# Row loads of layer 1's dense blocks: four blocks per load, three buffers, asked for two groups ahead

**Profiler page.** The page is one execution under the profiler, slowest core; times in us unless marked ns, Lnnn a source line. Parts: engine busy times, 40 slices in busy tenths (PEclk is TensorE's granted clock), DMA queues, the critical chain, the costliest instruction groups (busy, mean ns, idle before and its releaser), DMA issues.

```text
span 4137.7 us, 69393 instructions
## 1 busy us (share of the span) xinstructions
PE 3474.9 (84%) x21075; PEld 2983.4 (72%) x21076; DVE 2408.6 (58%) x9512; ACT 828.9 (20%) x2926; POOL 2718.4 (66%) x2860
## 2 busy tenths in 40 slices
PE   6868878877778787877799999998999989988985
PEld 6656676766666676776688787777777877877774
DVE  6768828854647456333466666666656665565652
ACT  4400000000000000000132232232223222222221
POOL 3167757775757677677666666666666677777761
PEclk9879989998989899876798898999888898898886
DMA  6355565565565554653455555555445455554441
GB/s 157 101 128 149 150 205 149 149 183 161 172 181 166 170 167 137 192 153 112 119 152 150 150 156 155 153 153 155 139 140 146 140 164 153 158 151 132 133 121 52
DMA packets 437633, 615.68 MB, mean 149 GB/s; under 512 B 72707, under 2 KB 346614, under 8 KB 437257
## 3 DMA queue, kind: packets, MB, share of 16 engines
q0 software_dynamic: 134208, 366.66, 31.7%
q1 hardware_dynamic: 295870, 239.48, 18.7%
q10 hardware_dynamic: 7178, 5.02, 0.5%
HBM read 482.98 MB, written 127.89 MB: 148 GB/s over the span
## 4 chain that ended last, share of the span: by engine, by line
PE 41%; DVE 17%; POOL 15%; issue 11%; DMA 10%; ACT 2%; SPq 2%; DVEq 2%; ACTq 0%; POOLq 0%
POOL msg L768 14%; PE part L1254 10%; PE psY L1407 7%; DMA old<-ytab 6%; PE psY L1405 4%; PE psD L1396 3%; PE psY L1321 3%; PE psY L1313 3%; DVE sel L1724 3%; PE psG L1204 2%; PE psD L1254 2%; PE psT L1417 2%; DVE wbuf L1931 2%; DMA msg<-ytab,srcT 1%; DVEq L497 1%
## 5 line engine op out<-in xcount | busy, mean ns | idle before, releaser
L768 POOL DMA_INDIRECT msg<-ytab,srcT x2600 | 2480.9, 954 | 1178.6 <-issue 745.9
L1254 PE MATMUL part<-sel,msg 128*128 128x96 f32 x7808 | 1076.9, 297 | 100.5 <-DMA msg<-ytab,srcT 100.3
L1254 PEld LDWEIGHTS part<-sel,msg 128*128 128x128 f32 x7808 | 1044.5, 214 | 115.7 <-DMA msg<-ytab,srcT 74.4
L1724 DVE TENSOR_SCALAR sel<-iota,relT,ewT 128x96 f32<-128x96 f32 x2600 | 703.9, 350 | 1.9 <-ACT accbuf L879 1.2
L1733 DVE TENSOR_TENSOR accbuf<-accbuf,part 128x192 f32 x488 | 171.7, 352 | 573.4 <-PE part L1254 508.3
L1313 PE MATMUL psY<-wbuf 128*128 128x196 f32 x1072 | 290.7, 375 | 119.1 <-DVE wbuf L1931 79.9
L1254 PE MATMUL psD<-sel,msg 128*128 128x96 f32 x2592 | 346.3, 292 | 36.1 <-DMA msg<-ytab,srcT 35.9
L1254 PEld LDWEIGHTS psD<-sel,msg 128*128 128x128 f32 x2592 | 338.7, 209 | 43.0 <-DMA msg<-ytab,srcT 41.2
L1407 PE MATMUL psY<-wbuf,new 128*128 128x256 f32 x1080 | 363.2, 466 | 0.0
L1313 PEld LDWEIGHTS psY<-wbuf 128*128 128x128 f32 x1072 | 167.7, 194 | 209.5 <-DVE wbuf L1925 169.1
L1321 PE MATMUL psY<-wbuf,old 128*128 128x128 f32 x1176 | 205.2, 328 | 127.6 <-DMA old<-ytab 127.0
(11 more groups left out here) (285 smaller groups left out, 4053.5 us busy)
## 6 DMA issues: line engine op xcount, KB each, us to landing
msg<-ytab,srcT POOLq DMA_INDIRECT x2600
old<-ytab SPq DMA_DIRECT2D x294, 128.0 KB
ytile<-new SPq DMA_DIRECT2D x270, 128.0 KB
ytile<-gb SPq DMA_DIRECT2D x66, 512.0 KB
new<-ytab SPq DMA_DIRECT2D x196, 128.0 KB
amat<-wbuf SPq DMA_DIRECT2D x72, 256.0 KB
ytab<-xS SPq DMA_DIRECT2D x99, 128.0 KB, 2.0
ytab<-msg SPq DMA_DIRECT2D x98, 128.0 KB, 1.8
```

What stands on the lines that cost most here:

```text
L768: pool.indirect_dma_start(msg[:, r * GT + j, :], None, ytab[q >= NG1], bass.IndirectOffsetOnAxis(ap=srcT[:, g * GT + j:g * GT + j + 1].bit ...
L1254: m = pe.matmul(slot[:, h * W:(h + 1) * W], msg[:, tile0 + j, h * P:(h + 1) * P], sel[:, sel0 + j, :], start=(j == 0), stop=(j == GT - 1))
L1724: t = v.tensor_scalar(sel[:, r * GT + j, :], iota[:, 0:W], relT[:, g * GT + j:g * GT + j + 1], ewT[:, g * GT + j:g * GT + j + 1], ALU.is_e ...
```

**Timings so far.**

| | before |
|---|---|
| median of 3 runs | 4135.73 us (4120.77 to 4141.99) |
| profiled execution: time / span | 4139.56 us / 4137.7 us |
| PE, PEld busy | 84%, 72% |
| DVE, ACT, POOL busy | 58%, 20%, 66% |
| mean granted TensorE clock | 0.876 |
| DMA | 615.68 MB, mean 149 GB/s |
| chain that ended last, `DMA old<-ytab` | 6% of the span |

**Task.**

```python
def _gcn_conv(x, src, dst, ew, W, b, n_nodes):
    xW = x @ W
    deg = jax.ops.segment_sum(ew, dst, num_segments=n_nodes) + 1.0
    dinv = jnp.where(deg > 0, jax.lax.rsqrt(deg), 0.0)
    norm = dinv[src] * ew * dinv[dst]
    agg = jax.ops.segment_sum(norm[:, None] * xW[src], dst, num_segments=n_nodes)
    agg = agg + (dinv * dinv)[:, None] * xW
    return agg + b
...
h1 = jax.nn.relu(_gcn_conv(x, src, dst, edge_weight, W1, b1, n))
h2 = jax.nn.relu(_gcn_conv(h1, src, dst, edge_weight, W2, b2, n))
...
x = x + gnn(_layernorm(x), edge_index, edge_weight, W1, b1, W2, b2)
x = x + moe(_layernorm(x)[None], router_w, w1, b1, w2, b2)[0]
```

**Modification.** One load brings the rows of up to four blocks (512 KB, one of 13 a stretch, the last with one block), into one of three buffers of four blocks (`new`, unused in layer 1, in place of four one-block pieces of `work`). The load for group n is put in the program where group n - 2 falls in the slots, and ahead of all matrix stores of its slot; it waits for the blocks of the load three before. The matrix stores keep their place and size. All of `work` is cleared at the start in place of three elevenths of it.

```diff
--- before.py
+++ after.py
@@ -61,7 +61,8 @@
 HB = NB // PIECES
 KW = WT * HB
 HOT = 4
-TB = 4
+TB = 3
+AHEAD = 2
 FINAL = 1
 SHORT = R * (NI - 1) + FINAL - (NG - GD)
 PER = [R - 1] * SHORT + [R] * (NI - 1 - SHORT) + [FINAL]
@@ -120,6 +121,8 @@
 
 TILE, TILE_AT, BLOCK_AT, SUM_AT = dense_places()
 CHUNKS = -(-HB // BLOCKS)
+QUAD_AT = [BLOCK_AT[c * HB + b] for c in range(PH * PIECES) for b in range(0, HB, BLOCKS)]
+QUADS = len(QUAD_AT)
 BLOCKS1 = PH * PIECES * HB
 PASSES = -(-PH // 2)
 STEPS2 = PASSES * NB
@@ -219,10 +222,8 @@
     aggS = tile(KD * P).rearrange("p (k n) -> p k n", k=KD)
     assert at2[0] == 11 * D
     hS2 = work[:, 8 * D:10 * D]
-    rows_in = [x2, free, hS2[:, 0:D], hS2[:, D:2 * D]]
     low_t, key_t = work[:, 5 * D:5 * D + ND], [work[:, 8 * D - ND:8 * D], past]
     assert 2 * ND <= 3 * D
-    assert len(rows_in) == TB
     at2[0] = 0
 
     def row(words):
@@ -296,6 +297,7 @@
     ysb = [new[:, (5 + u) * D:(6 + u) * D] for u in range(2)]
     got = [[new[:, (7 + 2 * u + c) * D:(8 + 2 * u + c) * D] for c in range(2)] for u in range(2)]
     x22 = new[:, 11 * D:12 * D]
+    rows_in = [new[:, (3 + u * BLOCKS) * D:(3 + (u + 1) * BLOCKS) * D].rearrange("p (r n) -> p r n", r=BLOCKS) for u in range(TB)]
     rows2 = [new[:, (12 + u) * D:(13 + u) * D] for u in range(2)]
     mats2 = [new[:, (14 + u) * D:(15 + u) * D] for u in range(2)]
 
@@ -551,7 +553,19 @@
     def landed2(j):
 
         r = j % 2
-        return 16 * (len(range(r, BLOCKS1, TB)) + 2 * (j // 2 + 1))
+        return 16 * (len(range(r, QUADS, TB)) + 2 * (j // 2 + 1))
+
+    def quad_of(j):
+
+        return j // HB * CHUNKS + j % HB // BLOCKS
+
+    def blocks_of(u):
+
+        return min(BLOCKS, HB - u % CHUNKS * BLOCKS)
+
+    def blocks_through(u):
+
+        return u // CHUNKS * HB + min(HB, (u % CHUNKS + 1) * BLOCKS)
 
     def uses(k):
 
@@ -625,17 +639,17 @@
             load_x2(s)
             store_out(s)
 
-        def load_rows(j):
-            wait(sp, s_block, j - TB + 1)
-            b = j % NB
-            sp.dma_start(rows_in[j % TB], ytab[0][b * P:(b + 1) * P, :]).then_inc(s_rowsin[j % TB], 16)
-
-        def store_mat(j):
-
-            p, c, b = j // (PIECES * HB), j // HB % PIECES, j % HB
-            n = min(BLOCKS, HB - b)
+        def load_rows(u):
+            b, n = u // CHUNKS % PIECES * HB + u % CHUNKS * BLOCKS, blocks_of(u)
+            if u >= TB:
+                sp.wait_ge(s_block, blocks_through(u - TB))
+            sp.dma_start(rows_in[u % TB][:, 0:n, :], ytab[0][b * P:(b + n) * P, :].rearrange("(r p) d -> p r d", p=P))\
+                .then_inc(s_rowsin[u % TB], 16)
+
+        def store_mat(u):
+            p, c, b, n = u // (PIECES * CHUNKS), u // CHUNKS % PIECES, u % CHUNKS * BLOCKS, blocks_of(u)
             if b == 0:
-                sp.wait_ge(s_mat, sum(place <= BLOCK_AT[j] for place in TILE_AT))
+                sp.wait_ge(s_mat, sum(place <= QUAD_AT[u] for place in TILE_AT))
             to = amat[p // 2, c * HB + b:c * HB + b + n, :, p % 2 * DW:(p % 2 + 1) * DW].rearrange("b p d -> p b d")
             sp.dma_start(to, mat_nodes[:, b:b + n, :]).then_inc(s_matout, 16)
 
@@ -647,11 +661,12 @@
             sp.wait_ge(s_y1out[k], XIN + NB // YS * 16)
         for k in range(1, NS1 + 1):
             if k < NI:
-                for j, n in enumerate(BLOCK_AT):
+                for u, n in enumerate(QUAD_AT):
+                    if CUM[k] <= n - AHEAD < CUM[k + 1]:
+                        load_rows(u)
+                for u, n in enumerate(QUAD_AT):
                     if CUM[k] <= n < CUM[k + 1]:
-                        load_rows(j)
-                        if j % HB % BLOCKS == 0:
-                            store_mat(j)
+                        store_mat(u)
             store_y2(Slot(k, k % 2, col=slot_word(sp, C1, k)))
             if k <= FILLS:
                 if k == 1:
@@ -1316,9 +1331,11 @@
             b = j % HB
             if b == 0:
                 pe.wait_ge(s_mat, sum(place <= BLOCK_AT[j] for place in TILE_AT))
-            pe.wait_ge(s_rowsin[j % TB], (j // TB + 1) * 16)
+            u = quad_of(j)
+            rows = rows_in[u % TB][:, b % BLOCKS, :]
+            pe.wait_ge(s_rowsin[u % TB], (u // TB + 1) * 16)
             for k in range(KD):
-                m = pe.matmul(psY[k][:, 0:DW], rows_in[j % TB][:, k * P:(k + 1) * P], mat[:, b * DW:(b + 1) * DW],
+                m = pe.matmul(psY[k][:, 0:DW], rows[:, k * P:(k + 1) * P], mat[:, b * DW:(b + 1) * DW],
                               start=b == 0, stop=b == HB - 1)
             m.then_inc(s_block, 1)
 
@@ -1488,7 +1505,7 @@
         v.memset(ew_g[:, FULLC, :], 0.0)
         v.memset(xblock(NB - 1), 0.0)
         v.memset(xS[0][:, :], 0.0).then_inc(s_pads, 1)
-        link(v.memset(work[:, 5 * D:8 * D], 0.0))
+        link(v.memset(work, 0.0))
         link(v.memset(resb, 0.0))
         v.memset(one, 1.0)
         v.memset(dinv[:, NB:NB + 2], 0.0)
```

**Predicted.** GpSimd was taken to bound the six block stretches: 350 gathers at 1.25 us, 437 us, plus 18 us for contention, 455 us for 545. That saves 90 us, less about 2 us for the memset: 4048 us, range 4005 to 4090.

**Outcome.** Change in run time: -2.8%.

| | before | after |
|---|---|---|
| median | 4133.45 us (4 runs, 4120.77 to 4141.99) | 4016.74 us (4 runs, 4011.36 to 4020.79) |
| profiled execution: time / span | 4139.56 us / 4137.7 us | 4011.36 us / 4009.1 us |
| mean granted TensorE clock | 0.876 | 0.89 |
| DMA | 615.68 MB, mean 149 GB/s | 615.65 MB, mean 154 GB/s |
| first to last dense block | 519 to 1760 us: 1241 us | 517 to 1629 us: 1112 us |

The ratio is 0.9719, 95% interval [0.9691, 0.9748]: 117 us by the medians, 129 us between the two profiled executions. First to last dense block take 1241 - 1112 = 129 us less; from the last block to the end it is 2378 us before and 2380 us after.

A forecast was written before the change was run, and what follows sets the result against it.

The forecast's parts named there:

- The main cause: Layer 1's block stretches: row loads come late because the sync engine first waits for ScalarE's result of a slot, 779.3 us in all.
- Nearly all of the 127 us of TensorE's row waits go.: Layer 1's six block stretches: loads asked for two groups ahead remove nearly all of TensorE's 127.0 us idle for rows.
- What takes over is GpSimd, 1.25 us a gather.: Block stretches: GpSimd becomes the limit, its 350 gathers needing 437 us at 1.25 us each, where each took 1.56 us.
- The sum: Six block stretches: 455 us in place of 545, a saving of 90 us, less about 2 us for the memset.
- outside the stretches nothing moves: Outside the six block stretches: no change in time, since GpSimd is saturated there.
- 18 us added for contention: Block stretches: gathers and row loads delay each other a little, DMA share some 0.85; 455 us, 18 above the bound.
- The larger memset costs 2 us.: Start of the kernel: the larger clearing costs about 2 us.
- Fewer gaps may bring a higher clock.: Block stretches: TensorE's own work is 411.8 us at a clock of 0.80 to 0.89; fewer gaps may raise it.
- The way to the other side: Block stretches: 78 exposed 512 KB loads, 2.5 us each, cost 195 us against 127 saved, 4204 us; slower by over 0.5%: 0.02.

**Why the prediction was right, and where its sizes were off.**

The prediction was 4048 us, 4005 to 4090; measured were 4016.74 us. Direction and mechanism held; the gain was 117 us where 88 were forecast. The stretches named below are the six parts of layer 1 in which four dense blocks run beside each group of four gathers.

- **The main cause** was named rightly: the loads of the dense blocks' rows stood in the sync engine's one queue behind its wait for a slot's finished rows, and TensorE wanted them at once. With nothing changed in the kernel before but the place of the loads, one group earlier, it took 4018.3 us against 4132.8, where the whole change took 4016.7. With the large loads and the three buffers of the change, but the loads put back at their own group, it took 4108.1 us. The queue's wait for finished rows is as long as it was (779.3 us before, 781.4 us after). By the Trainium skill, page "DMA: Bandwidth & Descriptors", section "Anatomy of one DMA — SWDGE (gpsimd) path", any semaphore wait happens on the issuing sequencer ahead of dispatch, and the DMA engines do not wait on semaphores. The section is written on GpSimd's DMAs; the timeline of the sync engine's queue agrees: before the change the first load of a slot was issued at 924.6 us, 1.1 us after ScalarE's result was complete, though TensorE had been done with the block in its buffer for 5.8 us.
- **"Nearly all of the 127 us of TensorE's row waits go."** Right: none is left.
- **"What takes over is GpSimd, 1.25 us a gather."** Right: in a block stretch after the change 52 gathers take 64 us, 1.23 us each, and 72.7% of the chain of waits there is gathers, 23.3% the space between them.
- **The sum, mis-sized by 29 us.** The prediction took the 350 gathers inside the six block stretches at 1.25 us each (437 us, a bound of 108 us on the gain there), added 18 us for contention and 2 us for the clearing, and left 88 us. The bound inside the stretches was about right: there GpSimd lost 112 us to TensorE. But neither of the two additions came (20 us), and "outside the stretches nothing moves" was wrong by 9 us: that much GpSimd lost between the stretches, while TensorE caught up. 88 + 20 + 9 = 117 us. The direct measure stood in the rows of before: GpSimd waited 137.4 us for TensorE in 55 waits, of which 0.30 us each is the space that two gathers have anyway. That leaves 121 us, and layer 1's gathers took 121 us less (1635.1 us for 1755.7).
- **18 us added for contention: this did not come.** The DMA share in the stretches rose from 0.66 to 0.74 up to 0.80 to 0.93, at up to 293 GB/s, about as forecast (some 0.85), and GpSimd's pace did not suffer (1.23 us a gather at 293 GB/s). This is the largest of the terms that were off.
- **"The larger memset costs 2 us."** It cost nothing to be seen: the first gather starts at 224.0 us, before at 225.3 us.
- **"Fewer gaps may bring a higher clock."** Right: 0.92 to 1.00 in the stretches for 0.80 to 0.89 (1 is 2.4 GHz). TensorE's busy time in the second of the six stretches fell from 75.5 to 57.8 us at nearly the same number of instructions; at 75.5 us it would not have fitted into the 64 us that the stretch now takes. The clock went with the gaps: with large loads at their own group, TensorE idle for rows for 136.7 us, it was 0.81 to 0.89 in the stretches, and with nothing changed but the place of these loads, and no such idle time, 0.94 to 1.00 from the first to the last block of each. What the clock gave apart from the gaps was not run alone.
- **The way to the other side**, large loads that hold up the gathers (4204 us), did not happen: GpSimd kept its pace, and splitting each load in four changed nothing (4012.9 us for 4016.7 us). Its price was too low, though: with the large loads put back at their own group, one that was asked for at 894.0 us let TensorE start at 900.55 us, 6.5 us later, where 2.5 us were assumed.

**What to carry to other kernels.**

A queue in program order is late as a whole when one of its waits is: look at what stands behind the longest wait, and put requests that are already possible ahead of it; moving them by one group gave here, within what the medians resolve, the gain that was built with three times the buffer room and fourfold loads (4018.3 us for 4016.7). When an engine is saturated outside the stretches that you change, look at its own waits for others over the whole stage, less the space that its instructions have anyway (here 137 - 16 = 121 us; 117 us came by the medians), before you add terms for the changed stretches alone. A wait that remains on an engine with slack counts only as far as it reaches the saturated one: in the kernel before with only its loads one group earlier, TensorE still waited 40.7 us for rows, and GpSimd 11 us more than in the kernel after.

**What the runs showed of the hardware.**

Four loads of 128 KB and one of 512 KB, asked for at the same place, came to the same time (4012.9 and 4016.7 us), though the sync engine issued four times as many of them. With gathers, row loads and stores together the core moved 293 GB/s over 64 us at a DMA share of 0.93, and 52 gathers went out in that time as they do elsewhere (1.23 us each). And TensorE's row waits are a poor measure of the time: 136.7 us of them went with 4108 us, 127.0 us with 4133 us, 36.6 and 40.7 us with 4019 and 4018 us, none with 4013 and 4017 us; GpSimd's waits (110.3, 139.9, 29.9, 20.2, 11.6 and 9.1 us, in the same order) put the kernels in the order of their times within what the runs scatter. Less 0.30 us a wait they are 95.6, 121.0, 17.3, 8.2, 0.2 and 0.1 us, and the time of layer 1's gathers, 1732.1, 1755.7, 1653.1, 1644.4, 1635.7 and 1635.1 us, follows them within 2 us.
